# Attention contexts on two column tiles of 64, with denominators and division of their own

## The chip, the cores and the metric

The kernel runs on one core of a Trainium2 chip. The metric is the time of one execution on the device in microseconds, taken as the median of several runs. The engines of the core work beside each other and meet at semaphores: TensorE (PE in the profile, PEld its loads of weights), VectorE (DVE), ScalarE (ACT), GpSimd (POOL) and the queue of direct memory accesses that SyncE (SP) feeds. PSUM has eight banks of 128 partitions x 512 float32.

## The reference, cut to what matters

Two layers, each an attention and an expert layer, act on x of 4 items x 256 rows x 256. Only the second attention is touched by the change. Its core is, for 16 heads of an item:

```python
    kv_rope = kv_c * cos[None] + _rotate_half(kv_c) * sin[None]
    ...
    scores = jnp.einsum('bhsr,bhlr->bhsl', q_r, k_r)
    attn = jax.nn.softmax(scores, axis=-1)
    ctx_c = jnp.einsum('bhsl,bld->bhsd', attn, kv_rope)
    ctx_lat = jnp.einsum('bhsd,hkd->bshk', ctx_c, w_kc_kv)
    out = ctx_lat.reshape(b, s, H * K) @ Wo.T
```

`kv_rope` has 64 columns and is the same for all heads; 256 queries meet 256 keys. The layers around it: a first attention on the context, a dense expert layer of 8 experts (layer 0), and at the end an expert layer that picks 2 of 8 experts for each row (layer 1).

## The kernel before

**The program.** Each engine has its own list of instructions, written as Python generators that a function `run_all` advances in steps, the same steps on every engine. `attn1(b)` is the second attention of item b, `ffn0(b)` the dense expert layer of item b, `ffn1_head(b)` the router of the last layer, `plan` and `tiles` the last expert layer. `run_all` interleaves `attn1(b)` with `ffn0(b + 1)`; the last steps of `attn1(b)` (`before` there) lie among the first of `ffn0(b + 2)` and `attn1(b + 1)`. The order on an engine is thus fixed by hand, and an engine that waits holds up everything behind it in its list.

**`attn1` before the change.** Norm of x into f (VectorE, L1617, with the power of the variance on GpSimd, L743), transposes on TensorE (L1125), a split into a leading and a trailing part (ScalarE L1001, VectorE L1853, into f2s), query projection on TensorE (L1357), copies and splits of the queries (ScalarE L1018 and L1020, GpSimd L804, for item 3 VectorE L1862). Then 16 heads of scores in rows (L1376) for VectorE's row maxima (L1869), with the output projection of the item before (L1336) between them. Then a loop over h: scores again, transposed, so that keys lie on partitions (L1396 and L1397), their exponential on ScalarE into one of three buffers `pT` (L1037), and two steps later `values(h)`: four matmuls (L1417), two query halves by two key halves, with the probabilities as weights and kv and a column of ones moving, so that contexts come out with queries on partitions and the denominator in column 64. For each two heads VectorE takes the reciprocal (L1894) and the product (L1896) into `ctxn`. For each four heads `turn_ctx` transposes them on TensorE (L1435) and ScalarE copies them twice: once rounded (`cT_hi`, L1043) and, for items 0 to 2, once whole (`cT_full`, L1045), so that GpSimd can take the trailing part (`cT_lo`, `ctx_split`, L804). For item 3 VectorE takes it (L1881).

**`ffn0` beside it.** Eleven pairs of gate and up matmuls (L1200); ScalarE copies each (L941) and forms the sigmoid by exp, log and exp (L944, L934, L936), with VectorE between (L1788) and after (L1781). Then the down matmuls (L1232), ScalarE's copies (L961), VectorE's products with the routing weights (L1807), their sum on TensorE (L1218), and VectorE's sums into f and x (L1812, L1814) and statistics (L1610).

**The end.** Item 3 runs beside the routers of items 0 to 2 and the plan of the last layer. VectorE's plan (L1940 to L1968) gives each row its slot, GpSimd scatters the rows in twelve indirect transfers (L761) with splits of weights between (L752), and `tiles` starts with the transposes of what was scattered (L1515).

The lines that hold the change:

```python
                            at, frm = (h % 2 * T + t) * P, (b * T + lt) * (DC + 1)
                            ins = pe.matmul(bank_v(b, h // 2)[:, at:at + P], pT[:, n % 3, lt, t * P:(t + 1) * P], kv_all[:, frm:frm + P],
                                            start=(lt == 0), stop=(lt == 1))
```

Of the kernel before, what the change touches and what calls it, by code (L numbers as in the profile page):

```python
# [65 lines left out]
def run_all(attn0, fold, keys, ffn0, attn1, ffn1_head, weights, plan, tiles):  # L66
# [64 lines left out]
    take(heads[0])  # L131
    take(a)
    take(before, None)
    take(a)
# [46 lines left out]
def flamingo(nc, d, out):  # L181

    ctx = ExitStack()
    with ctx:
# [22 lines left out]
        pT = probs[:, :].rearrange("p (n t s) -> p n t s", n=3, t=T)  # L207
# [22 lines left out]
        kv_all = sb("kv", [P, B * T * (DC + 1) + P - DC - 1])  # L230
        kv = kv_all[:, 0:B * T * (DC + 1)].rearrange("p (n c) -> p n c", n=B * T)
# [5 lines left out]
        rden = sb("rden", [P, 2, 2, T])  # L237
# [9 lines left out]

# [56 lines left out]
        ctxn = passing("ctxn", [P, T, NH, DC])  # L304
# [93 lines left out]
        for n in ("neg_half_set mask_f mask_sum var_eps rstd_ready "  # L398
                  "rope_step kT_ready k_hi k_split stats_done fx_ready f0_ready f2_ready f3_ready zero_set perm_set qk_sb qk_ready s0_ready "
                  "s0_masked max0 exp0 attn0_step x1_ready x2_ready x3_ready half_set w1_hi w1_lo "  # L400
                  "fT0_ready fT2_ready fT3_ready fT0_sb f2_hi f2_lo q_full cT_full fT3_sb fTb_ready su_ready gu_ready gu_sb eg_exp eg_one eg_log eg_ready he_ready "
                  "router_step router_sb router_exp th_ready hs_ready hsT_ready hsT_sb "
                  "d_ready de_sb cde_ready w_used y_sum a_fold a_sb b_fold b_sb m_fold m_hi m_lo g_fold g_hi g_lo act_const "
                  "q_ready q_hi q_split s_ready m_ready mT_ready mT_sb sT_ready p_ready pv_ready ctx_ready pv_step "
                  "cT_ready cT_hi cT_lo o_ready r1_ready chosen_ready rank_ready plan_step slots_ready table_ready wk_ready "
# [84 lines left out]
        def ctx_left(eng, n):  # L490

            eng.wait_ge(S_["cT_full" if n <= 4 * (B - 1) else "cT_lo"], n)

        def bank_v(b, pr):

            return bank[(7, 4 if b < B - 1 else 3)[pr % 2]]
# [39 lines left out]

        def bank_c(b):

            return bank[0 if b < B - 1 else 4]


# [172 lines left out]
        def _(pool):  # L714
# [70 lines left out]
            def rotate():  # L785
# [9 lines left out]
                done(pool.memset(kv[:, :, DC:DC + 1], 1.0), "rope_step")  # L795
                done(pool.memset(kv_all[:, B * T * (DC + 1):], 0.0), "rope_step")
# [25 lines left out]
            def ctx_split(b, ks):  # L822

                for k in ks:
                    pool.wait_ge(S_["cT_full"], 4 * b + k + 1)
                    less(flat(ctxs[:, 1, 2 * k:2 * k + 2]), full[(SPLITS * b + 4 + k) % 2], flat(ctxs[:, 0, 2 * k:2 * k + 2]), "cT_lo")


            X2 = {B: 0, B + 1: 1, B + 3: 2, B + 5: 3}
            for n, b in enumerate(LN_ORDER):  # L830
                if n in X2 and b:
                    ctx_split(b - 1, (0, 1))
# [30 lines left out]
        def _(act):  # L863
# [132 lines left out]
            def attn1(b):  # L996
# [30 lines left out]
                if b == 0:  # L1027
                    act.wait_ge(S_["b_fold"], 2)
                for h in range(NH + 4):
                    if h < NH:  # L1030
                        n = NH * b + h
                        act.wait_ge(S_["sT_ready"], n + 1)
                        if n >= 3:
                            act.wait_ge(S_["pv_ready"], n - 2)
                        if h == 1:
                            copy_max(1)
                        done(act.activation(flat(pT[:, n % 3]), bank1(b, FILL_ST + h)[:], ACT.Exp), "p_ready")  # L1037
# [1055 lines left out]
```

## Time and profile before

| what | us |
|---|---|
| median of three runs | 462.91 (461.87 to 463.69) |
| span of the profiled execution, first to last instruction | 459.7 |
| TensorE busy | 391.6 |
| VectorE busy | 261.2 |
| ScalarE busy | 248.4 |
| GpSimd busy | 135.8 |
| context matmuls L1417 | 67.6 |
| transposes of contexts L1435 | 9.8 |

The span is what the profile sees; the time of a run is some 3 us longer. A busy share is an average over stretches with different bounds, so the rows below follow single stretches: a row of the timeline tells when a group of instructions began, how long it lasted and, in brackets, how long the engine had been idle before it and what ended that.

### The profile page before, as it was taken

How to read it: one execution, taken by the hardware profiler on the slowest of the kernel's cores; microseconds unless marked ns; L12 is line 12 of the kernel's file. 1: busy time of each engine (PE TensorE's matmuls, PEld its weight loads, DVE VectorE, ACT ScalarE, POOL GpSimd, SP SyncE). 2: the span in 40 equal slices, each digit the busy share in tenths (PEclk: the TensorE clock that was granted, in tenths of full speed). 3: DMA queues.
4: the chain of work that ended last, by engine and by line, in shares of the span. 5: the costliest groups of instructions: out<-in, count | busy, mean ns of one | idle time of the engine just before them, and what ended most of it. 6: DMA issues, size and time to landing. Idle time of an engine off the chain costs nothing. (4 is left out here: it accounts for less than half of the span.)

```text
span 459.7 us, 7898 instructions
## 1 busy us (share of the span) xinstructions
PE 391.6 (85%) x2691; PEld 330.2 (72%) x2691; DVE 261.2 (57%) x732; ACT 248.4 (54%) x507; POOL 135.8 (30%) x140
## 2 busy tenths in 40 slices
PE   1659994957988988998998898877999699999996
PEld 0335682546688777988777896766899589898885
DVE  0889434347713457823539623648873258655795
ACT  1013786428189648489466698544465255554332
POOL 4724200007101137102056011243448850000650
PEclk9999996859599999999999999989999989999999
DMA  5996800192011002010011020003236433311321
GB/s 153 300 330 205 104 2 0 32 325 77 2 23 25 3 0 48 1 31 18 2 24 25 1 48 1 2 23 91 75 99 198 159 105 92 98 64 60 91 93 46
DMA packets 30743, 35.37 MB, mean 77 GB/s; under 512 B 5712, under 2 KB 25792, under 8 KB 30448
## 3 DMA queue, kind: packets, MB, share of 16 engines
q1 hardware_dynamic: 26304, 28.11, 20.3%
q0 software_dynamic: 4400, 6.75, 6.5%
q8 instruction: 22, 0.36, 0.3%
q14 instruction: 17, 0.14, 0.1%
HBM read 25.61 MB, written 7.60 MB: 72 GB/s over the span
## 5 line engine op out<-in xcount | busy, mean ns | idle before, releaser
L1417 PE MATMUL bank<-kv,probs 128*128 128x128 f32 x512 | 67.6, 275 | 5.3 <-ACT negmT L1010 4.8
L1417 PEld LDWEIGHTS bank<-kv,probs 128*128 128x128 f32 x512 | 62.5, 192 | 6.2 <-issue 6.2
L1037 ACT ACTIVATE probs<-bank 128x512 f32<-128x512 f32 x64 | 37.5, 593 | 17.3 <-PE bank L1397 17.2
L1869 DVE TENSOR_REDUCE negm<-bank 128x2 f32<-128x512 f32 x64 | 41.4, 688 | 5.1 <-PE bank L1376 4.8
L1396 PE MATMUL bank<-Qs,Kh 128*128 128x256 f32 x128 | 39.0, 326 | 0.0
L1376 PE MATMUL bank<-Kh,Qs 128*128 128x256 f32 x128 | 32.1, 346 | 7.7 <-ACT fold_d L1020 3.0
L941 ACT ACTIVATE gu_all<-bank 128x512 bf16<-128x512 f32 x44 | 25.9, 593 | 19.9 <-PE bank L1200 19.7
L752 POOL TENSOR_TENSOR W<-w_in,W 128x512 fp32r<-128x512 f32 x24 | 29.9, 1277 | 21.3 <-issue 21.3
L741 POOL TENSOR_SCALAR veps<-mv 128x2 f32<-128x2 f32 x12 | 2.7, 226 | 110.4 <-DVE mv L1613 110.4
L1357 PE MATMUL bank<-f2s,Mq 128*128 128x256 f32 x192 | 29.2, 309 | 5.1 <-DVE f2s L1853 2.6
L1397 PE MATMUL bank<-Qm,Kl 65*128 65x256 f32 x128 | 33.5, 284 | 0.0
L1555 PE MATMUL bank<-W,Qm 128*128 (+1 forms) x114 | 32.4, 421 | 0.4 <-DVE Qm L1978 0.4
L1336 PE MATMUL bank<-Go,ctxs 128*128 128x256 f32 x192 | 30.9, 282 | 1.4 <-DVE ctxs L1881 1.4
L1357 PEld LDWEIGHTS bank<-f2s,Mq 128*128 128x128 f32 x192 | 26.2, 207 | 7.8 <-DVE f2s L1853 3.8
L1376 PEld LDWEIGHTS bank<-Kh,Qs 128*128 128x128 f32 x128 | 21.8, 215 | 11.9 <-DVE negm L1869 4.8
L1097 ACT ACTIVATE gt<-bank 128x256 f32<-128x256 f32 x35 | 13.5, 385 | 31.0 <-PE bank L1555 30.9
L1894 DVE RECIPROCAL rden<-bank 128x4 f32<-128x4 f32 x32 | 5.8, 180 | 42.9 <-PE bank L1417 42.9
L1200 PE MATMUL bank<-fTb,late 128*128 128x256 bf16 x176 | 27.9, 287 | 0.5 <-ACT gu_all L941 0.5
L1232 PE MATMUL bank<-late,egh 128*128 128x256 bf16 x144 | 21.6, 286 | 7.6 <-DVE egh L1781 7.2
L1807 DVE TENSOR_SCALAR des<-des,comb 128x256 bf16<-128x256 bf16 x64 | 16.9, 311 | 19.6 <-ACT des L961 12.9
L774 POOL DMA_INDIRECT ga<-ys,slot x12 | 11.6, 966 | 54.0 <-DMA ys<-y 50.6
L1336 PEld LDWEIGHTS bank<-Go,ctxs 128*128 128x128 f32 x192 | 26.1, 188 | 1.7 <-DVE ctxs L1881 1.6
(213 smaller groups left out, 914.9 us busy)
## 6 DMA issues: line engine op xcount, KB each, us to landing
Qm<-Qs SPq DMA_DIRECT2D x32, 128.0 KB
xs<-f3A SPq DMA_DIRECT2D x1, 2432.0 KB, 9.9
Qm<-xs SPq DMA_DIRECT2D x19, 128.0 KB, 2.1
ys<-y SPq DMA_DIRECT2D x19, 128.0 KB, 2.0
w_q<-in_wq SPq DMA_DIRECT2D x2, 1024.0 KB, 17.9
w_o<-in_woT SPq DMA_DIRECT2D x1, 2048.0 KB, 10.9
w_in<-in_L_ffn_Wg SPq DMA_DIRECT2D x8, 256.0 KB, 4.8
w_in<-in_L_ffn_Wu SPq DMA_DIRECT2D x8, 256.0 KB, 3.0
```

Of the source, the lines that this page charges most:

```text
L752: done(pool.tensor_tensor(w1_matrix(e, m, 1), w_in[:, k % NWIN].rearrange("p (c i) -> p c i", c=IC), w1_matrix(e, m, 0).bitcast(F32), ALU. ...
L941: done(act.activation(flat(gu[:, j]), bank0(b, j)[:], ACT.Copy), "gu_sb")
L1037: done(act.activation(flat(pT[:, n % 3]), bank1(b, FILL_ST + h)[:], ACT.Exp), "p_ready")
L1200: ins = pe.matmul(bk[:, a * S:(a + 1) * S], w[:, c, j * P:(j + 1) * P], fTb[:, c], start=(c == 0), stop=(c == 1))
L1336: ins = pe.matmul(bank[4][:, t * H:(t + 1) * H], ctxs[:, pc, pr, t * P:(t + 1) * P], Go[:, pg, pr], start=(pr == 0 and k == 0), stop=(pr = ...
L1357: ins = pe.matmul(bk[:, j * S:(j + 1) * S], Mq[:, pm, c, pr * P:(pr + 1) * P], f2s[:, pf, c * S:(c + 1) * S], start=(k == 0), stop=(k == l ...
L1376: ins = pe.matmul(bk[:, t * S:(t + 1) * S], Qs[:, par, pr, t * P:(t + 1) * P], Kh[:, kb], start=True, stop=True)
L1396: pe.matmul(o, Kh[:, kt], Qs[:, par, pr], start=True, stop=False)
L1397: ins = pe.matmul(o, Kl[0:DC + 1, kt], Qm[0:DC + 1, qm_at(h)], start=False, stop=True)
L1417: ins = pe.matmul(bank_v(b, h // 2)[:, at:at + P], pT[:, n % 3, lt, t * P:(t + 1) * P], kv_all[:, frm:frm + P], start=(lt == 0), stop=(lt ...
L1555: ins = pe.matmul(bank_g(i)[:], x_of(i, px, c), weights_of(i, (2 * pw + c) * 512, 512), start=(k == 0), stop=(k == len(ps) - 1))
L1869: done(dve.tensor_reduce(negm[:, :, max_at(h)], rows(bank1(b, FILL_S + h)), AX.X, ALU.max, negate=True), "m_ready")
```

## The change

Contexts are computed turned. `context(q, j)` takes kv of 128 keys x 64 columns as weights and the probabilities of one head as the 256 moving columns, so a context comes out with its 64 columns on partitions. Two heads of different parity go to partitions 0 to 63 and 64 to 127 of one bank, two column tiles. Transposes on TensorE and the buffer `ctxn` are gone. Four heads (a quarter q) share one bank; `context(q, 0)` stands at step h = 4q + 3, `context(q, 1)` at h = 4q + 5.

Denominators: for items 0 to 2 GpSimd adds the two key halves of each head's probabilities (`sum_keys`), and TensorE multiplies a 128 x 64 block of ones with the sum, behind `context(q, 1)`; for item 3 TensorE takes both halves itself. Each denominator then stands on 64 partitions of `bank_den`. VectorE's `weigh_ctx` turns that bank in blocks of 32 x 32, takes reciprocals of one column per block, turns them back spread over each block, and multiplies. The product lands in `full`, from which ScalarE rounds (`cT_hi`) and GpSimd or VectorE takes the trailing part; ScalarE's whole copy is gone. Probabilities have seven buffers in place of three. Item 3's output projection goes by quarters into two banks, and the router step of `heads[0]` moves behind the end of item 2's attention.

```diff
-    take(heads[0])
     take(a)
     take(before, None)
+    take(heads[0])
...
+        key_sums = [f3A[:, at:at + S] for at in (0, 256, 1024, 1280)]
+        shares = [f3A[:, 512:1024], f[:, 1].rearrange("p t h -> p (t h)")]
...
                 if n in X2 and b:
-                    ctx_split(b - 1, (0, 1))
+                    sum_keys(b - 1, (0, 8))
+                    ctx_split(b - 1, (0,))
+                    sum_keys(b - 1, (8, 12))
+                    ctx_split(b - 1, (1,))
+                    sum_keys(b - 1, (12, 16))
...
-                        if n >= 3:
-                            act.wait_ge(S_["pv_ready"], n - 2)
+                        if n >= NPT:
+                            act.wait_ge(S_["pv_ready"], values_done(n - NPT))
+                            act.wait_ge(S_["p_sum"], min(n - NPT + 1, NH * (B - 1)))
...
-                        act.wait_ge(S_["cT_ready"], 4 * b + k + 1)
+                        act.wait_ge(S_["ctx_ready"], 4 * b + k + 1)
...
-                        done(act.activation(flat(ctxs[:, 0, 2 * k:2 * k + 2]), bank_c(b)[:], ACT.Copy), "cT_hi")
-                        if b < B - 1:
-                            done(act.activation(wait_full(act, b, 4 + k), bank_c(b)[:], ACT.Copy), "cT_full")
+                        done(act.activation(flat(ctxs[:, 0, 2 * k:2 * k + 2]), full[(SPLITS * b + 4 + k) % 2], ACT.Copy), "cT_hi")
...
+                    for lt in range(T):
+                        for par in range(2):
+                            ins = pe.matmul(bank_ctx(b, q)[par * DC:(par + 1) * DC, j * S:(j + 1) * S], kv[:, b * T + lt], p_rows(n + par, lt),
                                             start=(lt == 0), stop=(lt == 1))
...
+                def denominators(q):
+
+                    n = NH * b + 4 * q
+                    if b < B - 1:
+                        pe.wait_ge(S_["p_sum"], n + 4)
...
                     for j in range(2):
+                        for lt in range(T if b == B - 1 else 1):
+                            for par in range(2):
+                                i = n + 2 * j + par
+                                ins = pe.matmul(bank_den[par * DC:(par + 1) * DC, j * S:(j + 1) * S], ones[:],
+                                                p_rows(i, lt) if b == B - 1 else key_sums[i % 4],
+                                                start=(lt == 0), stop=(lt == 1 or b < B - 1))
...
-                    if 2 <= h <= NH + 1:
-                        values(h - 2)
-                    if h >= 7 and (h - 7) % 4 == 0:
-                        turn_ctx((h - 7) // 4)
+                    if h % 4 == 3 and h < NH:
+                        done(context(h // 4, 0), "pv_ready")
+                    if h % 4 == 1 and 5 <= h <= NH + 1:
+                        context(h // 4 - 1, 1)
+                        done(denominators(h // 4 - 1), "pv_ready")
...
+                def weigh_ctx(q):
+
+                    dve.wait_ge(S_["pv_ready"], 2 * (4 * b + q + 1))
+                    whole = wait_full(dve, b, 4 + q)
+                    share = shares[b == B - 1]
...
+                    done(dve.transpose(whole, bank_den[:]), "den_turned")
+                    own(dve, "den_turned")
+                    done(dve.reciprocal(rden[:], whole.rearrange("p (n c) -> p n c", c=32)[:, :, 0]), "pv_step")
+                    own(dve, "pv_step")
+                    done(dve.transpose(share, rden[:, :, None].to_broadcast([P, T * S // 32, 32])), "pv_step")
+                    own(dve, "pv_step")
+                    done(dve.tensor_tensor(whole, bank_ctx(b, q)[:], share, ALU.mult), "ctx_ready")
...
-                    if h >= 3 and h % 2 and h <= NH + 1:
...
+                    if h >= 6 and (h - 6) % 4 == 0:
+                        weigh_ctx((h - 6) // 4)
```

How the lists of the engines change, at three places. First VectorE at the end of item 2's dense expert layer, with item 1's attention beside it, before (des is the expert outputs, f and x the sums, rden and ctxn the reciprocals and divided contexts):

```order
L1807 TENSOR_SCALAR des<-des,comb 128x256 x12
L1894 RECIPROCAL rden<-bank 128x4
L1896 TENSOR_TENSOR ctxn<-bank,rden 128x2x2x64
L1807 TENSOR_SCALAR des<-des,comb 128x256 x4
L1812 TENSOR_TENSOR f<-bank,f 128x512
L1814 SCALAR_TENSOR_TENSOR x<-f,tgate,x 128x512
```

The same place after the change (fT is one of the two buffers `full`, f3A holds the spread reciprocals):

```order
L1828 TENSOR_SCALAR des<-des,comb 128x256 x16
L1919 STREAM_TRANSPOSE fT<-bank 128x512
L1921 RECIPROCAL rden<-fT 128x16
L1923 STREAM_TRANSPOSE f3A<-rden 128x512
L1925 TENSOR_TENSOR fT<-bank,f3A 128x512
L1833 TENSOR_TENSOR f<-bank,f 128x512
L1835 SCALAR_TENSOR_TENSOR x<-f,tgate,x 128x512
```

The four instructions of one division stand in one piece between the last product of expert outputs and the sum into f.

Second, ScalarE at the hand-over that follows, from the split of f (f2s) to the copies of the first queries (Qs), before:

```order
L886 ACTIVATE fT<-bank 128x512
L1001 ACTIVATE f2s<-bank 128x512
L1043 ACTIVATE ctxs<-bank 128x512
L1045 ACTIVATE fold_d<-bank 128x512
L1018 ACTIVATE Qs<-bank 64x512 x2
```

After:

```order
L909 ACTIVATE fT<-bank 128x512
L1024 ACTIVATE f2s<-bank 128x512
L1068 ACTIVATE ctxs<-fold_d 128x512
L1041 ACTIVATE Qs<-bank 64x512 x2
L1043 ACTIVATE fT<-bank 128x512
```

The copy of the last four contexts (ctxs) still stands between the two, and its source is now what VectorE's fourth division writes (fold_d), which VectorE has directly behind its own part of the split.

Third, VectorE ahead of the plan, in item 3, before (chosen and wk come from the router, sort_tmp on is the plan):

```order
L1744 TENSOR_TENSOR chosen<-onehot 128x16
L1746 TENSOR_REDUCE rsum<-el 128x2
L1748 RECIPROCAL rsum<-rsum 128x2
L1894 RECIPROCAL rden<-bank 128x4
L1896 TENSOR_TENSOR ctxn<-bank,rden 128x2x2x64
L1940 TENSOR_TENSOR sort_tmp<-bank,steps 128x40
```

After:

```order
L1772 TENSOR_SCALAR wk<-el,rsum,tgate_half 128x2 x2
L1919 STREAM_TRANSPOSE fT<-bank 128x512
L1921 RECIPROCAL rden<-fT 128x16
L1923 STREAM_TRANSPOSE f<-rden 128x512
L1925 TENSOR_TENSOR fT<-bank,f 128x512
L1972 TENSOR_TENSOR sort_tmp<-bank,steps 128x40
```

A whole division of four heads now stands where that of two heads stood.

## Rows read from the trace of the kernel before

**Rows 1.** The page's first part: busy us, share of the span, instructions.

```profile
PE 391.6 (85%) x2691; PEld 330.2 (72%) x2691; DVE 261.2 (57%) x732; ACT 248.4 (54%) x507; POOL 135.8 (30%) x140
```

**Rows 2.** Table of a stretch: length; busy PE, PEld, DVE, ACT, POOL; clock; DMA.

```profile
192.40:215.40 23.00, 19.88 (x172) 18.90 (x172) 8.18 (x28) 21.45 (x42) 2.21 (x3) 1.00 0.11 25
```

**Rows 3.** Timeline of that stretch, ScalarE and TensorE: start, us, instruction, [idle before].

```profile
197.95 0.60 ACT L941 ACTIVATE gu_all<-bank 128x512 bf16<-128x512 f32 x1 [0.31 <-PE bank L1200]
...
203.05 0.60 ACT L941 ACTIVATE gu_all<-bank 128x512 bf16<-128x512 f32 x1 [0.71 <-PE bank L1200]
...
207.31 0.62 ACT L1045 ACTIVATE fT<-bank 128x512 f32<-128x512 f32 x1
...
215.34 1.14 PE L1232 MATMUL bank<-late,egh 128*128 128x256 bf16 x9 [1.80 <-DVE egh L1781]
```

**Rows 4.** Timeline of TensorE: one head's scores and contexts, and the next scores.

```profile
161.49 0.36 PE L1396 MATMUL bank<-Qs,Kh 128*128 128x256 f32 x1
...
162.05 1.05 PE L1417 MATMUL bank<-kv,probs 128*128 128x128 f32 x8
162.86 0.36 PE L1396 MATMUL bank<-Qs,Kh 128*128 128x256 f32 x1
```

**Rows 5.** Timeline: fold matmuls on two column tiles, at full and half clock.

```profile
75.81 1.97 PE L1325 MATMUL bank<-w_o,w_kv 128*64 128x256 f32 x8 [4.23 <-DVE Kl L1824]
...
77.83 0.60 ACT L993 ACTIVATE Go<-bank 128x512 fp32r<-128x512 f32 x1 [1.68 <-PE bank L1325]
...
85.77 1.08 PE L1325 MATMUL bank<-w_o,w_kv 128*64 128x256 f32 x8
86.79 0.72 PE L1232 MATMUL bank<-late,egh 128*128 128x256 bf16 x5
```

**Rows 6.** Groups by line: operation xcount, busy us, mean ns, idle before.

```profile
L1812 DVE TENSOR_TENSOR f<-bank,f 128x512 f32<-128x512 f32 x4 | 2.8, 692 | 1.9 <-PE bank L1218 1.9
...
L1894 DVE RECIPROCAL rden<-bank 128x4 f32<-128x4 f32 x32 | 5.8, 180 | 42.9 <-PE bank L1417 42.9
...
L797 POOL TENSOR_TENSOR f3A<-f3A 128x256 f32<-128x256 f32 x1 | 0.7, 727 | 0.0
```

**Rows 7.** Timeline of the hand-over from item 1 to item 2, three engines.

```profile
227.24 0.69 DVE L1812 TENSOR_TENSOR f<-bank,f 128x512 f32<-128x512 f32 x1 [0.49 <-PE bank L1218]
...
231.64 0.63 PE L1125 MATMUL bank<-ident,f 128*128 128x128 f32 x4 [0.37 <-ACT fT L1045]
...
233.00 0.60 PE L1125 MATMUL bank<-ident,f 128*128 128x128 f32 x4
...
234.27 0.69 DVE L1853 TENSOR_TENSOR f2s<-bank,f2s 128x512 fp32r<-128x512 f32 x1 [0.36 <-ACT f2s L1001]
...
235.01 1.70 PE L1357 MATMUL bank<-f2s,Mq 128*128 128x256 f32 x12 [0.39 <-DVE f2s L1853]
...
236.75 1.21 ACT L1018 ACTIVATE Qs<-bank 64x512 fp32r<-64x512 f32 x2 [1.00 <-PE bank L1357]
```

**Rows 8.** Timeline of item 3: rank matmuls, plan, first transposes of the last layer.

```profile
337.95 0.29 PE L1492 MATMUL bank<-chosen,perm_c 128*128 128x8 bf16 x6
...
338.88 0.20 DVE L1940 TENSOR_TENSOR sort_tmp<-bank,steps 128x40 f32<-128x40 f32 x1 [0.47 <-PE bank L1497]
...
365.69 0.97 PE L1515 MATMUL bank<-ident,Qm 128*128 128x128 f32 x4 [1.96 <-DMA Qm<-xs]
```

**Rows 9.** Two stretches of item 2's hand-over, columns of rows 2, and a timeline row.

```profile
298.00:302.50 4.50, 1.95 (x14) 1.28 (x12) 2.11 (x5) 1.83 (x4) 1.89 (x2) 0.93 0.00 0
302.50:305.50 3.00, 2.89 (x15) 2.89 (x15) 0.70 (x3) 0.34 (x1) 3.00 (x5) 0.53 0.00 0
...
302.61 2.88 PE L1357 MATMUL bank<-f2s,Mq 128*128 128x256 f32 x12 [0.40 <-DVE f2s L1853]
```

**Rows 10.** Timeline of VectorE: norm passes without and with GpSimd beside them.

```profile
230.53 1.37 DVE L1617 TENSOR_SCALAR f<-x,mv,rstd 128x256 f32<-128x256 f32 x4
...
297.21 1.75 DVE L1617 TENSOR_SCALAR f<-x,mv,rstd 128x256 f32<-128x256 f32 x2
```

More of the change, by code:

```diff
@@ L488, in wait_full, with p_of, p_rows, values_done @@
             return full[(SPLITS * b + i) % 2]
[L490 to L496, printed above, removed]
+        def p_of(n):
+            return (probs if n % NPT < 3 else more_probs)[:, n % NPT % 3 * 512 if n % NPT < 3 else (n % NPT - 3) * 512:][:, 0:512]
+        def p_rows(n, lt):
+            return p_of(n)[:, lt * S:(lt + 1) * S]
+        def values_done(n):
+            q, i = divmod(n, 4)
+            return 2 * q + (1 if n < NH * (B - 1) and i < 2 else 2)
+        def bank_ctx(b, q):
+            return bank[((0, 4) if b < B - 1 else (2, 3))[q % 2]]
+        def bank_o(b, t):
+            return bank[4 + t][:, 0:H] if b == B - 1 else bank[4][:, t * H:(t + 1) * H]
+        bank_den = bank[7]
         def qm_at(h):
@@ L824, in ctx_split, with sum_keys @@
                 for k in ks:
-                    pool.wait_ge(S_["cT_full"], 4 * b + k + 1)
+                    pool.wait_ge(S_["cT_hi"], 4 * b + k + 1)
                     less(flat(ctxs[:, 1, 2 * k:2 * k + 2]), full[(SPLITS * b + 4 + k) % 2], flat(ctxs[:, 0, 2 * k:2 * k + 2]), "cT_lo")
+            def sum_keys(b, hs):
+                for n in range(NH * b + hs[0], NH * b + hs[1]):
+                    pool.wait_ge(S_["p_ready"], n + 1)
+                    if n == 0:
+                        pool.wait_ge(zeroed, 16)
+                    if n >= 4:
+                        pool.wait_ge(S_["pv_ready"], 2 * (n // 4))
+                    done(pool.tensor_tensor(key_sums[n % 4], p_rows(n, 0), p_rows(n, 1), ALU.add), "p_sum")
             X2 = {B: 0, B + 1: 1, B + 3: 2, B + 5: 3}
@@ L1398, in scores_T, with context @@
                     done(ins, "sT_ready")
[L1400 to L1410 removed]
+                def context(q, j):
+                    n = NH * b + 4 * q + 2 * j
+                    pe.wait_ge(S_["p_ready"], n + 2)
+                    if j == 0:
+                        if q >= 2:
+                            pe.wait_ge(S_["ctx_ready"], 4 * b + q - 1)
+                        elif b == B - 1:
+                            pe.wait_ge(S_["y_sum" if q else "de_sb"], B if q else NE * B)
+                        elif q == 0:
+                            pe.wait_ge(S_["hsT_sb"], 2 * (b + 2))
@@ L1450, in attn1 @@
                 if b == B - 1:
-                    for t in range(T):
-                        for pr in range(NP):
-                            output(b, t, pr)
+                    for q in range(4):
+                        for t in range(T):
+                            for pr in (2 * q, 2 * q + 1):
+                                output(b, t, pr)
                     yield
@@ L1842, in add_output @@
                 dve.wait_ge(S_["o_ready"], b + 1)
-                done(dve.scalar_tensor_tensor(x[:, b], rows(bank[4]), tgate[:, 1:2], x[:, b], ALU.mult, ALU.add), "x3_ready")
+                if b == B - 1:
+                    done(dve.scalar_tensor_tensor(x[:, b, 0], bank_o(b, 0), tgate[:, 1:2], x[:, b, 0], ALU.mult, ALU.add), "x3_half")
+                    done(dve.scalar_tensor_tensor(x[:, b, 1], bank_o(b, 1), tgate[:, 1:2], x[:, b, 1], ALU.mult, ALU.add), "x3_ready")
+                    own(dve, "x3_half")
+                else:
+                    done(dve.scalar_tensor_tensor(x[:, b], rows(bank[4]), tgate[:, 1:2], x[:, b], ALU.mult, ALU.add), "x3_ready")
                 own(dve, "x3_ready")
```

103 lines of the change are left out of this document (33 added, 70 removed).

## The prediction

> **What bounds the kernel now.** I read the busy shares first, then a table by stretch, then single engines in order of time. TensorE is busy 85% of the span [rows 1], which suggests that any TensorE time saved is gained. The stretch in which one item's attention runs beside the next item's dense expert layer says otherwise: of 23.0 us ScalarE is busy 21.45 and TensorE 19.88 [rows 2]. In order of time ScalarE waits there only twice after the first row, 0.31 and 0.71 us, both for TensorE, while TensorE at the end waits 1.80 us for a result that comes down the ScalarE chain (exp, log, exp, then VectorE's product, L1781) [rows 3]. So ScalarE is the bound up to that wait, and TensorE is the bound only for the 11 us after it. The stretch occurs three times (items 0, 1, 2). After it comes a hand-over to the next item that is a chain through all engines, VectorE's sum of the expert layer, norm, transposes, a split, the query projection, ScalarE's copies of the queries [rows 7]. The last item ends in another chain: routing plan on VectorE, twelve scatters on GpSimd, then the first expert tile, for which TensorE waits 1.96 us [rows 8].
>
> **What the edits cost, one by one.**
> TensorE before: a head's four context matmuls hold it from 162.05 to 162.86, 0.81 us, its four score matmuls 0.56 [rows 4]; every four heads have four transposes, 0.63 by the row of the same form [rows 7]. Four heads: 4 x 0.81 + 0.63 = 3.87 us.
> TensorE after: the nearest row has the very form, fold matmuls with 64 weight columns, alternating between the two halves of the output partitions, 256 columns moving. Four of them hold TensorE from 85.77 to 86.79, 1.02 us. At half clock ScalarE reads their result 2.02 us after their start [rows 5]. One after the other they would need twice the 0.81 of rows 4, since they stream twice the columns: 1.62 us, and 3.2 at half clock. So the two halves do run at once; 1.62 stays as the upper bound. A second group straight behind one takes about 0.85. Four heads need one single group and one pair: 1.02 + 1.9 = 2.9 us for items 0 to 2 and, with eight denominator matmuls, 1.02 + 2.75 = 3.8 for item 3. TensorE saves 12 x 0.95 + 4 x 0.1, about 12 us of work.
> At this place a rule speaks. The Trainium skill, "TensorEngine Tiling (Array Packing)", section Key Properties, says that a change of tiling mode drains TensorE. Rows 5 agree in size, 1.02 against 0.81 for the same streaming. Without a drain the saving in work would be 6 us larger (32 stretches of such matmuls x 0.2), and the sum below 0.8 us smaller, by two stretches in each of two hand-overs.
> VectorE before: per two heads a reciprocal and a product of 128x256. After: per four heads a turn of 128x512 out of PSUM, a reciprocal, a turn of 128x512 and a product of 128x512, each waiting for the one ahead. No turn is in this trace; the nearest rows are the 0.69 us of a 128x512 operation that reads PSUM and 0.18 us for a reciprocal [rows 6]. I take 0.69 for all three: 3 x 0.69 + 0.18 + 3 gaps of 0.04 = 2.4 us in one piece; bounds 1.7 (turns at half of 0.69) and 3.8 (at twice).
> GpSimd: 48 sums of 128x256, 0.72 us each by the row of that form [rows 6], 35 us on an engine 30% busy. Four (2.9 us) fit into the time of four heads in the first stretch. They are bounded by zero and by 0.7 us per hand-over where the last one (head 15) stands ahead of the norm's power in GpSimd's queue. I take zero: by (b) and (c) below the norm's statistics come later and head 15's exponential does not. GpSimd's work does touch VectorE: two norm passes took 1.75 us while GpSimd ran, four of them 1.37 otherwise [rows 10], so up to 1 us per hand-over may come on top; I keep it for the range.
> ScalarE: the second copy of each turned context is gone, 12 x about 0.5 us. Seven probability buffers in place of three take no wait away that the profile names.
>
> **Where this lies on the path.** Take the hand-over of item 1.
> (a) Up to 215.34 ScalarE loses one copy (0.5) and its two waits (1.02), at most: minus 1.5 us. The rest of TensorE's saving only lengthens its 1.80 us wait.
> (b) From there TensorE is the bound: head 12's step loses 0.81, head 13's gets a pair (1.9) for 0.81: plus 0.3.
> (c) The order on VectorE puts the third division straight behind the last expert product and ahead of the sum of the expert layer (L1812), on which everything waits. That sum waits 0.49 us today [rows 7]; with 2.4 us in front: plus 1.9. Ahead of it nothing is queued that could run meanwhile.
> (d) TensorE's wait for bank 0 (0.37) goes, but a pair (1.9) now stands where one head's 0.81 stood, between the transposes at 231.64 and 233.00: plus 0.7 together.
> (e) ScalarE's copy of the fourth context now waits for the fourth division, which VectorE starts only after the split at 234.27 (end 234.96). 2.4 + 0.5 later the query copies begin, 237.85; today 236.75: plus 1.1. Behind that copy are queued the query copies, the tanh of the expert layer's shared part and so GpSimd's splits and TensorE's scores; nothing hides it.
> Sum: plus 2.5 us. Items 0 and 1 have this hand-over: plus 5.0. For item 2 to 3 ScalarE and TensorE have a longer chain already (rows 9 lie in it); (a) to (c) give 0.7, the shorter way to the split takes it back: 0.
> Item 3: the scatter chain starts when the plan ends, so TensorE's time after it is hidden. VectorE now has the first division straight ahead of the plan. Its denominators stand on TensorE just ahead of one head's scores (0.56) and the rank matmuls (337.95 to 338.88, 0.9), so the plan starts 2.4 - 1.5 = 0.9 us behind them, and the ranks come 0.4 later: 2.75 us of matmuls stand ahead of them where two heads had 1.6, less 0.7 that the steps before leave free. Plus 1.3. The scatters and the first tile (365.69) [rows 8] move by as much.
> Waits in all: 5.0 + 0 + 1.3 = 6.3 us.
> (f) The clock. In the hand-over of item 2, TensorE was busy 1.95 of 4.5 us, and the granted clock then stood at 0.53 of full for 3 us, nearly all of it at the lower level, 1.2 of 2.4 GHz; twelve projection matmuls took 2.88 us where they take 1.70 [rows 7, 9]. After the change TensorE idles some 4 us ahead of the first transposes of the next item: from the end of the expert layer's matmuls to them it is 1.9 of (c) and 4.0 as today (227.24 to 231.64 less the 0.37), and it has two heads' scores and one group, 2.1 us, to fill 5.9. I take plus 1.0 for each of two hand-overs, bounded by zero and by 5 (ten us at half clock): plus 2.
>
> Sum 8.3. The profiled execution's span is 459.7, so 468.0; the runs' median is 462.91, 3.2 above the span, and I add the same 8.3: **471.2 us**. Half a per cent (460.6 to 465.2) is about what a measurement tells from no change.
>
> **The rivals.**
> *TensorE is the bound after all*: the 12 us saved come off, 451 us. For it: 85% busy, no TensorE wait over 1.8 us in the stretches. Against: ScalarE's 21.45 of 23.0 us and the place of the divisions. The Trainium skill, "TensorEngine Tiling (Array Packing)", section Theoretical Speedup, gives up to twofold for 64 columns, which would lead here; rows 5 show that speed for the matmuls themselves, and rows 2 that the stretch does not hang on them. Chance 0.12.
> *It cancels*: if VectorE's turns cost half of what I take (a division of 1.7) and the clock holds, (c) falls to 1.2 and (e) to 0.4: two hand-overs of 1.1 and 0.6 at the plan, 2.8, and less if item 2 gains 1: about 465. Chance 0.17.
> *The clock stays low*: ten us at half clock in the two hand-overs, 5 us each in place of 1: 479 to 480. It decides if the projections and the shared part of the expert layer run at the lower level in both. Chance 0.16.
> *The halves do not run at once*: then 104 pairs (64 of contexts, 40 of denominators) take 0.4 us more, 42 us, 30 net of the saving; with half of it under ScalarE's cover and my waits 486. Two rows at two clocks speak against it. Chance 0.03.
> *My forecast*, 466 to 477: chance 0.52.
>
> **Range and chances.** 460 to 481 leaves out most of the first rival (0.10), the fourth, and 0.05 of the low clock. Slower: 0.52 + 0.16 + 0.03 = 0.71; same 0.16; faster 0.13.
>
> **What would show it.** Right: TensorE's matmul time for contexts falls by over 10 us while its idle grows by more; the first stretch ends 1 to 1.5 us earlier by ScalarE; the sum of the expert layer starts about 2 us after the last expert product in place of 0.5; ScalarE idles over 1 us for VectorE ahead of the query copies; VectorE's plan starts 1 us after the ranks. A group of four column-tiled matmuls takes about 1.0 us, a turn 0.6 to 0.7. Wrong: if the turns take 0.35, if the stretch shortens by more than 1.5 us, or if TensorE's idle stays as it is.

## The result, and the profile after

The changed kernel takes 486.9 us (485.67 to 487.88, four runs) where the kernel before, beside it, takes 462.4: a ratio of 1.053 (1.050 to 1.056). It is slower, as forecast, but by 24.5 us and not by 8.3. Some executions took over 1.5% longer than the fastest of their kernel, at a lower granted clock; the medians below leave them out, the ranges in brackets do not. The profiled execution's span is 484.9 us, 25.2 above that of before, and the rest goes by that span. In the changed kernel's numbering the expert layer's sum is L1833, the query projection L1380, the scores L1399, the transposed scores L1419, contexts L1438, denominators L1455, the division L1919 to L1925.

Busy shares of the page of the changed kernel, to be held against [rows 1], and the granted clock of 40 slices in tenths:

```profile
PE 395.7 (82%) x2531; PEld 303.3 (63%) x2531; DVE 285.4 (59%) x733; ACT 241.5 (50%) x495; POOL 169.7 (35%) x187
...
PEclk9999996968998988998998999977999979999999
```

TensorE has become busier, 395.7 for 391.6 us. Its work did shrink. The next two rows give the busy time of the context matmuls and of the denominators over the whole span:

```profile
sum 484.00, PE 35.58 PEld 15.81; mean PE 17.79 PEld 7.91
```

```profile
sum 484.00, PE 20.87 PEld 11.83; mean PE 10.43 PEld 5.92
```

Together 56.5 us, against 67.6 + 9.8 = 77.4 for contexts and their turns before (a line's time counts its overlap with its neighbours). Yet the whole rose: the other lines take longer, the output matmuls L1359 33.3 us for 30.9, the down projection 23.9 for 21.6. Line PEclk gives a reason: slices of 6, 7 and 8 tenths stand all along the span, whose mean clock is 0.930 of full, 0.955 before.

The table by stage shows where. I cut the span at five starts: down projection (L1253), sum (L1833), query projection, scores, transposed scores, down projection of the next item. Columns as in [rows 2], five rows for item 0 and five for item 1:

```profile
149.94:165.65 15.71, 14.79 (x100) 10.33 (x100) 6.64 (x21) 7.48 (x13) 3.99 (x5) 0.89 0.00 1
165.65:176.03 10.38, 5.88 (x27) 3.16 (x25) 5.74 (x14) 1.82 (x3) 3.02 (x5) 0.67 0.01 2
176.03:186.23 10.20, 8.88 (x61) 7.76 (x61) 5.84 (x21) 7.66 (x15) 5.62 (x5) 1.00 0.23 52
186.23:202.33 16.10, 13.45 (x97) 12.42 (x95) 13.70 (x21) 5.64 (x10) 5.84 (x5) 0.89 0.01 2
202.33:225.47 23.14, 18.17 (x142) 12.78 (x140) 10.33 (x26) 20.70 (x41) 10.15 (x15) 1.00 0.10 24
225.47:241.16 15.69, 14.77 (x100) 10.39 (x100) 6.41 (x21) 7.47 (x13) 3.98 (x5) 0.89 0.01 2
241.16:248.90 7.74, 3.26 (x26) 1.90 (x24) 5.75 (x14) 1.82 (x3) 3.03 (x5) 1.00 0.00 0
248.90:259.10 10.20, 8.88 (x60) 7.76 (x61) 5.84 (x21) 7.66 (x15) 5.61 (x5) 1.00 0.23 53
259.10:275.21 16.11, 13.46 (x98) 12.40 (x95) 13.72 (x21) 5.64 (x10) 5.85 (x5) 0.89 0.01 2
275.21:298.35 23.14, 18.16 (x141) 12.77 (x139) 10.34 (x26) 20.71 (x40) 10.10 (x14) 1.00 0.10 24
```

Beside the same stages of the kernel before, of the changed kernel with matmuls put into TensorE's waits (e5_fill_half, below) and of the forecast (clock in brackets where it is not 1.00):

| stage | before, items 0 and 1 | after, item 0 | after, item 1 | e5, item 1 | forecast of the change |
|---|---|---|---|---|---|
| down projection to sum | 11.9 | 15.71 (0.89) | 15.69 (0.89) | 14.10 | (b), (c): +2.2 |
| sum to query projection | 7.8 | 10.38 (0.67) | 7.74 | 7.75 | (d): +0.7 |
| query projection to scores | 9.4 | 10.20 | 10.20 | 10.19 | (e): +1.1 |
| scores to transposed scores | 13.3 | 16.10 (0.89) | 16.11 (0.89) | 14.67 | 0 |
| transposed scores to down projection | 23.1 | 23.14 | 23.14 | 22.93 | (a): -1.5 |
| sum | 65.5 | 75.53 | 72.88 | 69.64 | +2.5, and (f) +1.0 |

Two periods give 10.1 + 7.4 us. Item 2 to 3, from the down projection to the transposed scores, takes 50.3 for 45.6, plus 4.7; from there to the first expert tile 41.2 for 39.3, plus 2.0; the tiles 95.0 for 94.0 (their first 10 us at 0.68 of full clock for 0.83); what lies ahead of the table's first row plus 0.1. Sum 25.2.

The hand-over of item 1 on VectorE, which answers to [rows 7]: the last expert product, the third division, the sum.

```profile
238.22 0.63 DVE L1828 TENSOR_SCALAR des<-des,comb 128x256 bf16<-128x256 bf16 x2 [2.97 <-ACT des L984]
238.77 0.70 DVE L1919 STREAM_TRANSPOSE fT<-bank 128x512 f32<-128x512 f32 x1
239.51 0.25 DVE L1921 RECIPROCAL rden<-fT 128x16 f32<-128x16 f32 x1
239.80 0.71 DVE L1923 STREAM_TRANSPOSE f3A<-rden 128x512 f32<-128x512 f32 x1
240.55 0.69 DVE L1925 TENSOR_TENSOR fT<-bank,f3A 128x512 f32<-128x512 f32 x1
241.16 0.68 DVE L1833 TENSOR_TENSOR f<-bank,f 128x512 f32<-128x512 f32 x1
```

The division stands where the forecast put it, 2.4 us long, a turn 0.7. From the product's end (238.85) to the sum are 2.3 us, 0.49 before. A little later in the same hand-over, VectorE and ScalarE:

```profile
248.15 0.69 DVE L1879 TENSOR_TENSOR f2s<-bank,f2s 128x512 fp32r<-128x512 f32 x1 [1.22 <-ACT f2s L1024]
...
248.76 0.71 DVE L1919 STREAM_TRANSPOSE fold_d<-bank 128x512 f32<-128x512 f32 x1
...
250.54 0.69 DVE L1925 TENSOR_TENSOR fold_d<-bank,f3A 128x512 f32<-128x512 f32 x1
...
251.26 0.63 ACT L1068 ACTIVATE ctxs<-fold_d 128x512 fp32r<-128x512 f32 x1 [3.14 <-DVE fold_d L1925]
...
251.80 1.19 ACT L1041 ACTIVATE Qs<-bank 64x512 fp32r<-64x512 f32 x2
```

The fourth division stands behind the split of 248.15; ScalarE idles 3.14 us for its product, and the query copies begin 2.90 us after the projection (248.90), 1.74 in [rows 7]. That is (e). What comes of it was not forecast. VectorE's routing of the item (which expert each row goes to) is now late enough that two more of its operations meet GpSimd's query splits:

```profile
257.22 1.47 DVE L1731 SCALAR_TENSOR_TENSOR pick<-ids,at_f,pick 128x8 f32<-128x8 f32 x2
...
257.24 2.64 POOL L813 TENSOR_TENSOR Qs<-fold_d,Qs 64x512 fp32r<-64x512 f32 x2 [0.82 <-ACT fold_d L1043]
```

These two operations on 8 columns take 1.47 us in place of 0.36 before the change; the operations behind them met a split there too and took about as long. Then TensorE, which waits for VectorE's row maxima:

```profile
261.17 0.51 PE L1359 MATMUL bank<-Go,ctxs 128*128 128x256 f32 x3
...
263.45 0.79 PE L1399 MATMUL bank<-Kh,Qs 128*128 128x256 f32 x2 [1.76 <-DVE negm L1895]
...
264.04 0.84 PE L1359 MATMUL bank<-Go,ctxs 128*128 128x256 f32 x3
```

After 1.76 us of idle, behind 0.89 two rows earlier, three output matmuls take 0.84 us where they took 0.51: the lower level, 1.2 of 2.4 GHz.

### The profile page after: what moved, and what is told of

Same layout as the page of the kernel before. It is cut to its first block and busy times, and to the rows that moved or that the text cites. A ratio compares the mean times of both kernels' runs of the same rounds, so it can differ in the third digit from the quotient of the medians.

```text
span 484.9 us, 7650 instructions
## 1 busy us (share of the span) xinstructions
PE 395.7 (82%) x2531; PEld 303.3 (63%) x2531; DVE 285.4 (59%) x733; ACT 241.5 (50%) x495; POOL 169.7 (35%) x187
## 5 line engine op out<-in xcount | busy, mean ns | idle before, releaser
L1419 PE MATMUL bank<-Qs,Kh 128*128 128x256 f32 x128 | 39.5, 331 | 10.5 <-ACT more_probs L1062 6.3
L1399 PE MATMUL bank<-Kh,Qs 128*128 128x256 f32 x128 | 32.5, 346 | 10.8 <-DVE negm L1895 5.6
L1380 PE MATMUL bank<-f2s,Mq 128*128 128x256 f32 x192 | 30.9, 320 | 7.7 <-DVE f2s L1879 4.2
L1419 PEld LDWEIGHTS bank<-Qs,Kh 128*128 128x128 f32 x128 | 24.8, 194 | 18.3 <-ACT more_probs L1062 8.9
L1380 PEld LDWEIGHTS bank<-f2s,Mq 128*128 128x128 f32 x192 | 27.8, 219 | 10.6 <-DVE f2s L1879 5.7
L1359 PE MATMUL bank<-Go,ctxs 128*128 128x256 f32 x192 | 33.3, 297 | 0.0
L1399 PEld LDWEIGHTS bank<-Kh,Qs 128*128 128x128 f32 x128 | 22.5, 221 | 15.1 <-DVE negm L1895 8.1
L846 POOL TENSOR_TENSOR f3A<-more_probs 128x256 f32<-128x256 f32 x27 | 19.6, 728 | 34.2 <-ACT more_probs L1062 18.8
L1253 PE MATMUL bank<-late,egh 128*128 128x256 bf16 x144 | 23.9, 308 | 9.0 <-DVE egh L1802 8.2
L846 POOL TENSOR_TENSOR f3A<-probs 128x256 f32<-128x256 f32 x21 | 15.2, 728 | 44.9 <-ACT probs L1062 24.7
L1359 PEld LDWEIGHTS bank<-Go,ctxs 128*128 128x128 f32 x192 | 28.6, 205 | 0.5 <-issue 0.4
L984 ACT ACTIVATE des<-bank 128x512 bf16<-128x512 f32 x32 | 19.0, 597 | 19.7 <-PE bank L1253 18.5
```

What stands on the lines that cost most here:

```text
L846: done(pool.tensor_tensor(key_sums[n % 4], p_rows(n, 0), p_rows(n, 1), ALU.add), "p_sum")
L1359: ins = pe.matmul(bank_o(b, t), ctxs[:, pc, pr, t * P:(t + 1) * P], Go[:, pg, pr], start=(pr == 0 and k == 0), stop=(pr == NP - 1 and k == 2))
L1380: ins = pe.matmul(bk[:, j * S:(j + 1) * S], Mq[:, pm, c, pr * P:(pr + 1) * P], f2s[:, pf, c * S:(c + 1) * S], start=(k == 0), stop=(k == l ...
L1399: ins = pe.matmul(bk[:, t * S:(t + 1) * S], Qs[:, par, pr, t * P:(t + 1) * P], Kh[:, kb], start=True, stop=True)
L1419: pe.matmul(o, Kh[:, kt], Qs[:, par, pr], start=True, stop=False)
```

## The experiments

All times are medians beside the kernel before; stages are those of the table.

**Half clock.** *Theory A: TensorE's waits bring it down to 1.2 GHz, and that costs a third of the loss. B: it is low only where it waits anyway.*

```diff
+            def fill(n, turned):
+                pe.wait_ge(S_["den_turned"], turned)
+                for _ in range(n):
+                    pe.matmul(bank_den[:, 0:P], ident[:], ident[:], start=True, stop=True)
...
+                    fill(18, 4 * b - 5)
                 pe.wait_ge(S_["f0_ready"], 2 * (b + 1))
```

> The changed kernel with extra 128x128 matmuls of the identity, whose results nobody reads, in bank 7 while TensorE waits: 10 ahead of the down projection, 18 ahead of the next item's first transposes, 4 and 12 (or 6) ahead of the second and third score matmuls, 14 ahead of the first expert-layer head, 22 ahead of the first expert tile. They take 1 to 3 us each where the trace shows TensorE idle for 1.3 to 3.8 us. Theory A (half clock costs about 9 of the 24.5 us, because TensorE works at 1.2 GHz after those idle times): 478 us, the stretches after them at a granted clock of 1.0. Theory B (half clock falls only where TensorE waits anyway, the loss is the divisions and the order): 486 to 489 us, whatever the clock does.

492.3 us: slower, and yet the clock was 1.00 in all ten stages. Each of these matmuls took 0.24 us, 18 of them 4.3, longer than the wait that they were to fill, and those in the scores stood behind a wait for a bank and came on top of it. So the run says nothing on the price. Half as many, those in the scores ahead of that wait:

> The changed kernel with about half the idle-time matmuls of e1_fill, where they took 0.24 us each and outlasted the waits: 6 ahead of the down projection, 9 ahead of the next item's first transposes, 2 and 5 (or 3) ahead of the second and third score matmuls and now in front of those matmuls' wait for a bank, 6 ahead of the first expert-layer head, 10 ahead of the first tile. Theory A (half clock costs what the stretches show: 1.6 us from the down projection to the sum, 2.6 from the sum to the query projection, 1.4 in the scores): in the profile these stretches take 14.1, 7.7 and 14.7 us at a granted clock of 1.0 in items 0 and 1, and the time is 477 to 481 us. Theory B (TensorE's waits move with it): the stretches stay at 15.7, 10.4 and 16.1 us, 486 us.

479.0 us (474.0 to 479.9), ratio 1.031 (1.022 to 1.040). Three stages of item 1:

```profile
219.92:234.02 14.10, 13.18 (x100) 9.33 (x100) 6.78 (x21) 7.52 (x14) 4.03 (x5) 1.00 0.00 1
234.02:241.77 7.75, 5.44 (x45) 3.99 (x43) 5.75 (x14) 1.82 (x3) 3.01 (x5) 1.00 0.01 2
251.96:266.63 14.67, 13.56 (x111) 12.72 (x109) 13.60 (x21) 5.64 (x10) 5.86 (x5) 1.00 0.01 2
```

14.1, 7.75 and 14.67, as theory A had it. Half clock thus costs 1.6 + 2.6 + 1.4 = 5.7 us in item 0 and 1.6 + 1.4 = 3.0 in item 1. The stage from the down projection to the sum takes 14.08 us at 1.00 without such matmuls too, in item 0 of e14 below. This profiled execution lost 5.7 us again in item 3, between the transposed scores and the plan (19.8 us at 0.66, 14.1 in the changed kernel's).

**The divisions.** *Theory A: they stand whole on the path. B: something else is late by as much.*

```diff
-                    done(dve.reciprocal(rden[:], ...), "pv_step")
...
+                    if b == B - 1 or q not in (2,):
+                        done(dve.reciprocal(rden[:], ...), "pv_step")
...
+                        done(dve.transpose(share, ...), "pv_step")
...
```

> The changed kernel in which the third division of items 0 to 2 leaves out its reciprocal and its second turn (it multiplies by what the previous group left there): 0.7 us of VectorE in place of 2.4 after the last expert product. Theory A (this division stands whole on the path of the expert layer's sum, 1.9 us for each of three items): 1.0 to 1.7 us come off each time, 482 us. Theory B (the sum would wait for TensorE or ScalarE anyway): within 1 us of 486.9.

483.9 us (483.6 to 492.8), a median of two runs only: 3 us less, short of theory A's 482. The profile shows the gain in its place. With the sum behind the short division,

```profile
164.51 0.70 DVE L1919 STREAM_TRANSPOSE fT<-bank 128x512 f32<-128x512 f32 x1
165.25 0.69 DVE L1926 TENSOR_TENSOR fT<-bank,f3A 128x512 f32<-128x512 f32 x1
165.86 0.68 DVE L1833 TENSOR_TENSOR f<-bank,f 128x512 f32<-128x512 f32 x1
```

the stage took 13.04 us at full clock in item 0, 1.05 less than the 14.1 of e5. That is all that was left out: reciprocal, one turn and their gaps are 1.03 us (my expectation, 1.7, had forgotten that the first turn stays). In item 1 the same stage took 17.6 us at a clock of 0.73 and gave it back. So at full clock the part left out stands whole on the path, as theory A has it.

> The changed kernel in which the fourth division of items 0 to 2 leaves out its reciprocal and its second turn: 0.7 us of VectorE in place of 2.4 behind the split of the queries' input. Theory A (ScalarE's copy of the fourth context, and the query copies behind it, wait for this division): 1.1 us come off in each of two hand-overs, 484.5 us. Theory B (something else is late by as much): within 1 us of 486.9.

 (the same edit with `(3,)`)

479.9 us (474.3 to 483.6), ratio 1.035 (1.025 to 1.045): 7 us less, three times what (e) could give. Query projection to scores took 9.37 us, scores to transposed scores 13.34 at 1.00, as before the change, in both items. So 0.8 + 2.8 us a period hang on this one division. e3 left work out, so the same place was tried with nothing left out (`turn_den` is the first turn and the reciprocal):

```diff
+                    if h in (17,) and b < B - 1:
+                        turn_den((h - 5) // 4)
```

> The changed kernel, nothing left out, in which the first turn and the reciprocal of the fourth division of items 0 to 2 stand ahead of VectorE's split of the queries' input, where VectorE waits 1.2 us for ScalarE, and only the second turn and the product behind it. Theory A (as in e3_fourth_short, it is the lateness of this division that costs 0.8 us up to the first scores and, by VectorE's routing beside GpSimd's splits and by half clock, 2.7 us in the scores): from the query projection to the first score 9.4 us, from there to the transposed scores 13.3 us, 479 to 481 us. Theory B (e3 was faster for having less work or by its clock): 10.2 and 16.1 us, 486 us.

480.4 us (477.7 to 482.5), ratio 1.038 (1.030 to 1.047). VectorE and GpSimd:

```profile
243.56 0.72 DVE L1918 STREAM_TRANSPOSE fold_d<-bank 128x512 f32<-128x512 f32 x1 [2.22 <-PE bank L1455]
...
253.16 0.36 DVE L1731 SCALAR_TENSOR_TENSOR pick<-ids,at_f,pick 128x8 f32<-128x8 f32 x2
...
253.37 2.67 POOL L813 TENSOR_TENSOR Qs<-fold_d,Qs 64x512 fp32r<-64x512 f32 x2 [1.00 <-ACT fold_d L1043]
```

The turn stands ahead of the split, in a wait; the two routing operations take 0.36 us again, since they end before GpSimd's next split begins, and the stages take 9.35 and 13.35 us. Theory A holds: 0.83 us of lateness cost 1.35 more at full clock through VectorE, and 1.4 on top through the clock. The 1.3 are there with and without filling matmuls: from the first score matmuls to the third ones the changed kernel takes 4.35 us (259.10 to 263.45), e5 4.36 and this run 3.04. The Trainium skill, "SBUF — State Buffer", section Who interferes with whom, says that a VectorE instruction with two inputs in SBUF contends with a GpSimd instruction that reads SBUF. These rows agree, 1.47 us beside a split and 0.36 between two.

**GpSimd's key sums.**

```diff
+                    w = S if n < 4 else 8
+                    done(pool.tensor_tensor(key_sums[n % 4][:, 0:w], p_rows(n, 0)[:, 0:w], ...
```

> The changed kernel in which GpSimd's key sums, but for the first four, add 8 of the 256 columns only (so the denominators are wrong); their waits and signals stay. Theory A (the key sums are hidden; GpSimd collides with VectorE by its query splits, which stay): 485 to 487.5 us. Theory B (the 48 sums of 0.72 us are the cause, by the denominators that wait for them and by VectorE's operations that stretch beside them): 480 us or less.

485.4 us (483.1 to 486.7), theory A: 35 us of GpSimd's work are hidden. The scores to the transposed scores still took 16.0 us.

**Term (a).** The first stretch did not shorten. First the copy alone, in the kernel before:

```diff
-  done(act.activation(wait_full(act, b, 4 + k), bank_c(b)[:], ACT.Copy), "cT_full")
+  done(act.activation(wait_full(act, b, 4 + k)[:, 0:8], bank_c(b)[:, 0:8], ACT.Copy), "cT_full")
```

> The kernel before the change with ScalarE's second copy of each turned context of items 0 to 2 cut to 8 of its 512 columns (so GpSimd splits stale numbers): 0.3 to 0.4 us less of ScalarE, twice in the stretch from the first transposed scores to the down projection (23.10 us) and twice in the hand-over. Theory A (ScalarE sets that stretch): 22.4 us each time, 460.5 us. Theory B (the stretch is set by ScalarE and TensorE in turns): 22.8 to 23.1 us, 462 us.

459.7 us, ratio 0.996 (0.992 to 1.000); the stretch took 23.09 and 23.10 us. The first copy took 0.20 us for 0.62, and a wait of 0.47 for gate matmuls stands behind it, where none was. So ScalarE alone does not set the stretch; theory B. In the changed kernel this is what stands ahead of those matmuls:

```profile
211.27 1.08 PE L1438 MATMUL bank<-more_probs,kv 128*64 128x256 f32 x8
...
212.19 1.03 PE L1455 MATMUL bank<-f3A,ones 128*64 128x256 f32 x8
...
213.15 0.61 PE L1221 MATMUL bank<-fTb,late 128*128 128x256 bf16 x4
...
213.80 0.60 ACT L964 ACTIVATE gu_all<-bank 128x512 bf16<-128x512 f32 x1 [1.80 <-PE bank L1221]
```

The pair of 1.9 us stands ahead of them in one piece, where one head's 0.81 stood, and ScalarE, which used to wait 0.71 us thereabouts [rows 3], waits 1.80. Denominators one head later:

```diff
+                    if h in (6, 10) and b < B - 1:
+                        done(denominators(h // 4 - 1), "pv_ready")
```

> The changed kernel in which the denominators of the first two groups of items 0 to 2 stand one head later on TensorE than the contexts, and their division and ScalarE's copy one head later too: two lone groups of column-tiled matmuls in place of a pair. Theory A (the stretch from the first transposed scores to the down projection did not get shorter, 23.14 us for 23.10, because gate matmuls stand behind pairs of 1.9 us and ScalarE waits 1.8 us for them): 22.0 to 22.6 us in each of three items, 483 to 485 us. Theory B (it is ScalarE's own work that sets the stretch, copy or no copy): 23.1 us, 487 us.

494.0 us (493.1 to 505.3), and the stretch 24.17: neither theory. The last gate matmuls did come 1.3 us earlier (16.7 us into the stretch for 18.0), but the second division, a head later too, now stood ahead of the last expert product (L1806), for which the down projection waits:

```profile
224.71 0.71 DVE L1923 STREAM_TRANSPOSE fold_d<-bank 128x512 f32<-128x512 f32 x1
...
226.49 0.69 DVE L1929 TENSOR_TENSOR fold_d<-bank,f3A 128x512 f32<-128x512 f32 x1
...
227.09 0.28 DVE L1806 TENSOR_TENSOR egh<-egh,gu_all 128x256 bf16<-128x256 bf16 x1
...
227.63 2.08 PE L1253 MATMUL bank<-late,egh 128*128 128x256 bf16 x9 [3.60 <-DVE egh L1806]
```

With the first group alone moved, and with both moved but the second division behind that product:

> The changed kernel in which only the first group of items 0 to 2 has its denominators one head later than its contexts, with division and copy one head later; the second division keeps its place ahead of the last expert products. Theory A (the pair ahead of the gate matmuls took the gain of the first stretch): ScalarE's wait of 1.8 us for those matmuls becomes 0.9 or less and the stretch from the first transposed scores to the down projection takes 22.0 to 22.5 us in place of 23.14. Theory B (the stretch is as long as TensorE's and ScalarE's turns make it, wherever the denominators stand): 22.9 to 23.2 us.

> As e6_spread, both groups' denominators one head later, but the second division moved behind the last expert product on VectorE (in e6_spread it stood ahead of it and the down projection began 1.0 us later, though the last gate matmuls came 1.3 us earlier). Theory A (the pairs took the gain): 21.8 to 22.3 us for the stretch. Theory B: 22.9 to 23.2 us.

487.9 and 484.6 us (one run each); the stretch took 22.69 us in both. ScalarE's wait fell to half:

```profile
210.78 0.60 ACT L964 ACTIVATE gu_all<-bank 128x512 bf16<-128x512 f32 x1 [0.94 <-PE bank L1221]
```

Between the theories: the pairs took 0.45 us, and neither run found more. What holds the stretch at 22.69 us, with the copy gone as well, was not isolated.

**Do the halves run at once?** Order of the four matmuls of a group changed (`for par` outside `for lt`).

> The changed kernel in which the four matmuls of a group run half by half (both blocks of keys of the even head, then both of the odd head) and not in turns. Theory A (the two halves of TensorE's columns run at once only where neighbours in the queue differ in their half): a group takes about 1.6 us at full clock in place of 1.02. Theory B (it is the streaming of 64 columns that is cheap): 1.0 us.

485.2 us. A group on TensorE, and two rows of a later one:

```profile
129.81 1.09 PE L1438 MATMUL bank<-probs,kv 128*64 128x256 f32 x8
...
130.83 0.38 PE L1419 MATMUL bank<-Qs,Kh 128*128 128x256 f32 x1
...
133.58 0.43 PE L1438 MATMUL bank<-probs,kv 128*64 128x256 f32 x1
...
133.59 0.43 PE L1438 MATMUL bank<-more_probs,kv 128*64 128x256 f32 x1
```

From 129.81 to 130.83: 1.02 us, theory B. The even head's matmuls are queued first, yet those of the odd head (its probabilities lie in more_probs) begin 0.01 us later: the halves run at once in either order. The Trainium skill, "TensorEngine Tiling (Array Packing)", section Key Properties, says that tiles operate independently; the rows agree.

**All repairs, and the kernel before with the same one.** e11 is e5 with e10 and a few more filling matmuls in the first hand-over; e13 moves the third division's first half too; e16 is e11 with e14; e12 is the kernel before with 26 filling matmuls at six places.

> The changed kernel, nothing left out, with the idle-time matmuls of e5_fill_half, a few more of them in the first hand-over (7 ahead of the first transposes, 4 ahead of the query projection, 3 and 2 in the scores), and the fourth division's first half ahead as in e10_fourth_ahead. Theory A (waits and half clock are the two causes and add up): from the query projection to the next down projection 9.4 + 13.3 + 23.0 us as before the change, 14.1 and 7.7 us on its other side, all at 1.0; a period of 67.5 us in place of 72.8, 468 to 473 us. Theory B (each repair alone had already taken what there is): 476 us or more.

464.8 us (464.0 to 469.6), ratio 1.008 (1.005 to 1.011): 22 us off, where e5 alone took 7.9 and e10 alone 6.5, and below theory A's 468 to 473. Part of the rest is no repair: the matmuls in the first hand-over speed up the kernel before too (e12).

> As e11_both, and the first turn and the reciprocal of the third division too stand earlier, ahead of the last two expert products, where VectorE waits 3 us for ScalarE. Theory A (the third division stands whole ahead of the sum of the expert layer): 0.6 to 1.0 us less from the down projection to the sum, 13.1 to 13.5 us, three times, 2 us faster than e11_both. Theory B (as in e2_third_short, where 1.7 us less of that division gave 1.05 us at full clock, TensorE has its share): 13.6 to 14.1 us.

466.8 us, no faster than e11: the stage fell to 13.46 as in theory A, but the query projection came 0.2 later, and item 3 ran at 0.72 of full clock for 18 us.

> e11_both with the first denominators one head later as in e14_one_spread, nothing left out. Theory A: 0.7 to 1.0 us less in each of three stretches than e11_both, 462 to 463.5 us, no faster than the kernel before and 6 us slower than that kernel with idle-time matmuls (456.5). Theory B: as e11_both, 465 us.

466.2 us, ratio 1.006 (1.003 to 1.008), not faster than e11 and short of theory A's 462 to 463.5, though the stretch was 22.46 for 22.92.

> The kernel before the change, nothing left out, with idle-time matmuls in bank 7: 7 ahead of the second item's first transposes, 4 ahead of the first query projection, 3 and 2 in its scores, 4 ahead of the third item's last turn of contexts, 6 ahead of the first tile. Theory A (half clock costs there too: in the first hand-over the scores took 15.5 us at 0.62 of full clock for 13.3 at full): 2 to 4 us faster, 459 to 461 us, faster than both kernels. Theory B (the first hand-over waits for its loads): within 1 us of 462.9.

456.5 us (453.6 to 458.1), ratio 0.985 (0.979 to 0.991): 1.5% faster than the kernel before, and so faster than both kernels. In the first hand-over the scores took 12.25 us at 1.00 in place of 15.46 at 0.62. With the clock held up in both, the changed kernel stays 8 us behind (464.8 to 456.5), even with its fourth division moved.

## Why the prediction missed

**Right.** TensorE's saving went past the path: four heads take 1.02 + 1.88 us by their starts (a group; a pair, 211.27 to 213.15) for 3.87, as priced, 12 us in all, and nothing came off. A turn took 0.70, a division 2.4, a key sum 0.73, as priced too. (b) and (c) together: 2.2 us forecast, 14.1 - 11.9 = 2.2 at full clock. (e): 1.1 forecast, 0.83 measured. The plan in item 3: 1.3 forecast; from the transposed scores to it 14.1 for 12.45, 1.7. First turn, plan and first tile, answering to [rows 8]:

```profile
360.41 0.72 DVE L1919 STREAM_TRANSPOSE fT<-bank 128x512 f32<-128x512 f32 x1 [0.98 <-DVE wk L1772]
...
362.80 0.19 DVE L1972 TENSOR_TENSOR sort_tmp<-bank,steps 128x40 f32<-128x40 f32 x1
...
389.93 1.14 PE L1538 MATMUL bank<-ident,Qm 128*128 128x128 f32 x4 [3.76 <-DMA Qm<-xs]
```

**Wrong, by steps.**

"The clock. ... I take plus 1.0 for each of two hand-overs" is the step that failed most. It looked at one place, up to the query projection (4 us of idle foreseen, 3.1 measured), and the clock fell at three: behind the wait ahead of the down projection, ahead of the first transposes, and in the scores. Measured 5.7 and 3.0 us, 8.7 for 2. The rival of the low clock had "5 us each" and 479 to 480, near in its size; it too placed all of it in the projections and the expert layer's shared part.

(e) stopped at the query copies. Behind them the chain goes on to VectorE's routing, which slid into GpSimd's splits: plus 1.35 at full clock, twice. I had kept contention with GpSimd for the range, as a matter of the new key sums; those cost nothing. It was splits that were there before.

(a), "ScalarE loses one copy (0.5) and its two waits (1.02), at most: minus 1.5", measured 0.0. ScalarE's 93% in [rows 2] were read as its being the bound. Cutting its copy gave nothing; ScalarE then waits for the gate matmuls, in TensorE's order, and the pairs took another 0.45. Why the other 1.1 us of the term did not come stays open. Twice 1.5 us of the sum.

(d), +0.7, measured 0.0: the pair does cost 1.16 us ahead of the projection, but without the old division in front of the norm, and without the 0.37 of wait that (d) did count, the first transposes came 3.2 us after the sum and not 4.4.

"For item 2 to 3 ... 0" measured 4.7. Its largest part is the stage from the down projection to the sum, 14.97 for 12.40 us with the granted clock at 1.00 in both: (b) and (c) again. The shorter way to the split did not take it back, as the query projection then came after 9.66 us for 9.40. With the clock held up in nearly all of it (e11, e12) 48.1 for 44.5 us is left, so 3.6 are the order's own. These are readings of stages; no run tried them one by one.

In all, the waits of 2.5 us a period were 4.2 at full clock (69.64 for 65.46), and half clock put 8.7 on top of the two periods. With 4.7 for item 2 to 3 and 3.0 from there to the end that is 24.8 of the 25.2 us. 486, given to the rival in which the halves do not run at once, is the measured time by accident: they did.

## What to carry to other kernels

A step that gets later is not priced at the engine that waits for it: follow it until the next wait that has slack, and see which engine's work it slides beside. Where TensorE is spared work that was not on the path, its idle time grows, and the matmuls behind each longer wait can run at half clock; price the stages behind each wait that grows at the lower level, or hold the clock up with matmuls whose results nobody reads, fewer than fill the wait and ahead of it in the queue. A high busy share of an engine does not make it the bound of a stretch: cut a bit of its work there and see.

## What was not expected of the hardware

The clock did not fall alike after like waits. Ahead of the down projection TensorE idled 2.12 us in items 0 and 1 and the stage behind ran at 0.89; in item 2 it idled 2.15 us and the stage ran at 1.00. Ahead of the first transposes it idled 3.09 us in item 0 (0.67 behind it) and 3.07 in item 1 (1.00). The times of one kernel spread with the clock granted over the span: three runs of e5 took 478.9 to 479.9 us at 0.950 to 0.953 of full clock, the fourth 474.0 at 0.960.

That 26 idle-time matmuls make a tuned kernel 1.5% faster was not expected either.
